# Splitting the attention weights into three bfloat16 parts, and moving the score steps nine places forward, in the dilated attention of a two-layer early-fusion network

## The chip, the core and the metric

The program runs on one core of one Trainium2 chip. A core has a matrix engine (TensorE, PE in the profile; its weight loads are PEld), a vector engine (VectorE, DVE), an activation engine (ScalarE, ACT), a general engine (GpSimd, POOL) and a queue engine that starts transfers (SyncE, SP). Each runs its own list of instructions in order, and they wait for each other by semaphores. The metric is the device time of one execution in microseconds (us).

## What is computed

32 images of 274 tokens (196 patches, a class token and 77 text tokens) and 128 channels pass through an image transformer, an attention layer, a mixture of experts, a dilated attention and a second mixture of experts. The change is in the dilated attention, which the reference writes so (cut; `OFFSETS` are 0 to 32 and 48, 64, 96, 128, 192, 256, which makes 39, with 8 heads of 16 channels):

```python
j = pos[None, :] - deltas[:, None]
valid = j >= 0
kg = k[:, :, jc]; vg = v[:, :, jc]                      # key and value of the token o places back
km = kg * (1.0 + scale_embed)[None, None, :, None, :]
scores = jnp.einsum('bhnd,bhond->bhon', q, km) / math.sqrt(HD)
scores = scores + eff_pb.T[None, :, :, None]
attn = jax.nn.softmax(jnp.where(valid, scores, -jnp.inf), axis=2)
out = jnp.einsum('bhon,bhond->bhnd', attn, vg) * if_gain
gate = jax.nn.sigmoid(x @ W_gate + b_gate)
return out_flat * gate @ W_out + b_out
```

So each token looks at 39 earlier tokens, one for each offset, and the softmax goes over the offsets.

## The kernel before

The function is `dilated_phase`. Channels stand on the 128 partitions and the 274 tokens along them. For each image the work is:

- **yT, qkv.** TensorE turns the normed image and multiplies it by four weights; ScalarE copies q, k, v and the gate out of one PSUM bank (`GB`, L1684 and L1771 to L1776).
- **sc**, 10 rounds. VectorE multiplies q with four shifted windows of k at once (L1873, tile `PR`, four buffers), and TensorE adds the products up over the channels of each head (L1699) into three banks `SB`, where (offset, head) stands on the partitions. The first round is preceded by three small products that set the mask (L1691).
- **mx, mred, mT, minus.** VectorE takes the maximum of the three banks (L1881 to L1884), TensorE and VectorE reduce it over offsets (L1706, L1888, L1713), ScalarE copies it (L1780), TensorE subtracts it (L1718), and ScalarE writes the exponentials to the float32 tile `AT` (L1789).
- **sum, rec, spread.** TensorE sums the exponentials (L1725), VectorE takes the reciprocal (L1894), TensorE spreads it over the channels (L1732), ScalarE copies it to `R` (L1785), GpSimd multiplies it with the gate (L1814).
- **pv**, one for each of the 39 offsets. TensorE spreads the row of weights of one offset over the 16 channels of each head: a product of `spread`, whose entries are 0 and 1, with `AT` (L1742, three banks `BB` in turn). VectorE multiplies it with the shifted v (L1905, tile `AV`, five buffers of four offsets). GpSimd adds four such results to one (L1804, L1807, L1810), and TensorE adds this one to the bank `AB` (**add**, L1667). From the ninth group of four on, fewer columns are computed (242, then 146).
- **gated, proj.** VectorE multiplies with `R` (L1910), TensorE multiplies by the output weights (L1750), and VectorE adds the result to the image (L1914).
- **st, rs, z** are the statistics and the norm of later images on VectorE (L1845 to L1856, `rs` once for four images), and **bias** an addition on GpSimd (L1818).

The order of each engine is made by `plan`. The 39 pv steps of each image are the ruler: each other step has a position on it, and stands right behind the pv of this position. Image g runs its own pv, sum, spread, add and proj; between them stand the sc, mx, mred, mT and minus steps of image g + 1 and the yT and qkv steps of image g + 2. VectorE has the ten sc rounds at the positions 1, 3, 5, 7, 10, 12, 14, 16, 19 and 21 (the table `SC`), TensorE four positions later; mx is at 25, mred at 28 on VectorE and 29 on TensorE, mT at 32, minus at 35; qkv at 17, 19, 21 and 23, proj at 14, z at 16, st at 33.

The bank `GB` serves yT, qkv, mred, mT, sum, spread and proj. `general` makes TensorE wait, before each of them, until the one before it has been copied out. TensorE can be at most three pv steps ahead of VectorE, for it has three banks `BB`.

## Time and profile before

| | us |
|---|---|
| median of 3 runs (5224.16 to 5227.99) | 5225.93 |
| the profiled execution | 5212.87 |
| its span | 5211.0 |
| PE busy | 4009.8 (77%) |
| DVE busy | 3553.8 (68%) |
| ACT busy | 2044.0 (39%) |
| POOL busy | 2362.2 (45%) |

The dilated attention lies in the span from about 3402 us to about 4660 us. The shares above are means over all phases; in this phase PE and DVE are both busy for most of the time and the DMA engines for 2%. A busy share counts an instruction from its start to its modelled end. TensorE's instructions overlap, so what one costs its queue is read from the starts of two neighbours. A float32 product stands in the trace as two weight loads and two MATMUL records, a bfloat16 product as one of each.

### The profile page before, as it was taken

The numbers are of one execution on the slowest core, as the hardware profiler recorded it, in microseconds if no ns is written. First come the engines' busy times: TensorE is split into PE (matmuls) and PEld (weight loads), VectorE is DVE, ScalarE is ACT, GpSimd is POOL, SyncE is SP. The second block draws the span as 40 slices with busy tenths as digits, with TensorE's granted clock in tenths as the row PEclk, the third lists the DMA queues.
The fourth block names the chain that finished last, engine by engine and source line by source line (L and its number), as shares of the span: only waits on it lengthen the run. The fifth ranks groups of instructions, "written<-read, shape, count | busy, mean of one in ns | idle before, by whom it ended". The sixth has DMA issues, their size and how long they took to land. (4 is left out here: it accounts for less than half of the span.)

```text
span 5211.0 us, 98262 instructions
## 1 busy us (share of the span) xinstructions
PE 4009.8 (77%) x31045; PEld 2928.0 (56%) x31045; DVE 3553.8 (68%) x11340; ACT 2044.0 (39%) x4899; POOL 2362.2 (45%) x2960
## 2 busy tenths in 40 slices
PE   8588888888888606888847797869999999973660
PEld 8466666666666503444434796546666666652550
DVE  3777777777777656777746434768888888875332
ACT  1366666666666504556535464311111111100220
POOL 2333333333333212222217566626666666657547
PEclk9799999999999857889978898979999999985785
DMA  6222232222222122222251222220000000021332
GB/s 205 80 77 74 72 85 71 78 76 77 79 72 77 34 74 60 63 67 60 64 172 52 68 71 63 74 68 5 4 5 4 5 4 5 4 61 56 104 106 77
DMA packets 378455, 332.93 MB, mean 64 GB/s; under 512 B 149377, under 2 KB 326993, under 8 KB 375393
## 3 DMA queue, kind: packets, MB, share of 16 engines
q1 hardware_dynamic: 355489, 284.65, 19.7%
q0 software_dynamic: 20224, 41.00, 2.7%
q8 instruction: 258, 4.23, 0.3%
q14 instruction: 244, 2.00, 0.1%
q10 hardware_dynamic: 2240, 1.05, 0.1%
HBM read 208.37 MB, written 116.52 MB: 62 GB/s over the span
## 5 line engine op out<-in xcount | busy, mean ns | idle before, releaser
L1742 PE MATMUL dil_ps<-dil_AT,dil_spread 128*128 128x274 f32 (+9 forms) x2496 | 706.6, 395 | 45.8 <-DVE dil_AV L1905 42.5
L615 DVE TENSOR_REDUCE vit_Mx<-vit_ps 128x2 f32<-128x394 f32 x1024 | 553.4, 564 | 133.4 <-PE vit_ps L358 95.6
L1804 POOL TENSOR_TENSOR dil_AV<-dil_AV 128x548 f32<-128x548 f32 (+8 forms) x288 | 402.4, 1397 | 464.3 <-DVE dil_AV L1905 459.8
L490 ACT ACTIVATE vit_PR<-vit_ps 128x394 f32<-128x394 f32 x1024 | 493.3, 497 | 297.3 <-PE vit_ps L371 245.0
L533 POOL CAST vit_parts<-vit_qk 128x197 bf16<-128x197 f32 x256 | 83.0, 355 | 1075.8 <-ACTq L482 1046.6
L1742 PEld LDWEIGHTS dil_ps<-dil_AT,dil_spread 128*128 128x128 f32 x2496 | 427.3, 191 | 251.5 <-issue 132.0
L1905 DVE TENSOR_TENSOR dil_AV<-dil_ps,dil_vpad 128x274 f32<-128x274 f32 (+9 forms) x1248 | 473.9, 410 | 120.0 <-PE dil_ps L1742 104.7
L1873 DVE TENSOR_TENSOR dil_PR<-dil_q,dil_kpad 128x1096 f32<-128x1096 f32 (+5 forms) x416 | 460.8, 1127 | 3.5 <-ACT dil_kpad L1771 3.1
L358 PE MATMUL vit_ps<-vit_KS,vit_QS 96*128 96x197 bf16 x2048 | 360.3, 260 | 102.2 <-DVE vit_Mx L615 72.7
L615 DVE TENSOR_REDUCE att_Mx<-att_ps 128x1 f32<-128x274 f32 x768 | 317.5, 439 | 141.6 <-PE att_ps L358 122.6
L941 POOL DMA_INDIRECT moe_zs<-moe_Z,moe_slot x276 | 266.0, 964 | 242.5 <-DVE moe_slot L1303 159.3
L371 PE MATMUL vit_ps<-vit_QS,vit_KS 99*128 99x197 bf16 x2048 | 345.0, 256 | 24.4 <-ACT vit_PR L490 5.3
L490 ACT ACTIVATE att_PR<-att_ps 128x274 f32<-128x274 f32 x768 | 279.5, 399 | 179.3 <-PE att_ps L371 158.3
L1810 POOL TENSOR_TENSOR dil_AV<-dil_AV 128x274 f32<-128x274 f32 (+4 forms) x320 | 323.3, 1010 | 25.1
L969 POOL DMA_INDIRECT moe_Z<-moe_ys,moe_slot x276 | 263.5, 955 | 103.2 <-issue 82.3
L358 PE MATMUL att_ps<-att_KS,att_QS 96*128 96x274 bf16 x768 | 233.6, 313 | 62.6 <-DVE att_Mx L615 41.1
L358 PEld LDWEIGHTS vit_ps<-vit_KS,vit_QS 96*128 96x128 bf16 x2048 | 164.2, 100 | 187.1 <-DVE vit_Mx L615 119.1
L371 PE MATMUL att_ps<-att_QS,att_KS 99*128 99x274 bf16 x768 | 228.0, 307 | 52.0 <-ACT att_PR L490 42.5
L533 POOL CAST att_parts<-att_qk 128x274 bf16<-128x274 f32 x64 | 24.7, 416 | 518.3 <-ACTq L482 518.3
L371 PEld LDWEIGHTS vit_ps<-vit_QS,vit_KS 99*128 99x128 bf16 x2048 | 172.4, 100 | 144.2 <-issue 111.8
L396 PE MATMUL vit_ps<-vit_PR,vit_VA 128*32 128x197 f32 x4096 | 243.1, 358 | 0.6 <-ACT vit_PR L490 0.4
L1174 ACT ACTIVATE moe_hid<-moe_ps,moe_Wb 128x128 f32<-128x128 f32 (+1 forms) x460 | 143.9, 389 | 187.6 <-PE moe_ps L1059 187.6
(325 smaller groups left out, 9361.9 us busy)
## 6 DMA issues: line engine op xcount, KB each, us to landing
vit_scr<-vit_parts SPq DMA_DIRECT2D x128, 295.5 KB, 3.8
emb_XI<-in_x SPq DMA_DIRECT2D x16, 1182.0 KB, 8.8
vit_QS<-vit_scr SPq DMA_DIRECT2D x128, 147.8 KB, 2.6
vit_KS<-vit_scr SPq DMA_DIRECT2D x128, 147.8 KB, 2.7
att_scr<-att_parts SPq DMA_DIRECT2D x32, 411.0 KB, 3.9
vit_QS<-vit_scr SPq DMA_DIRECT2D x128, 98.5 KB, 2.5
vit_KS<-vit_scr SPq DMA_DIRECT2D x128, 98.5 KB, 2.5
moe_xs<-moe_zs SPq DMA_DIRECT2D x152, 64.0 KB, 1.8
```

The costliest lines, as they stand in the source:

```text
L358: mm = e.matmul(SB[b][:, i * T:(i + 1) * T], QS[0:96, q, g, h, geo.start[t]:geo.start[t] + P], KS[0:96, q, g, h, :], start=True, stop=True)
L371: mm = e.matmul(SB[b][:, i * T:(i + 1) * T], KS[0:99, q, g, h, geo.start[t]:geo.start[t] + P], QS[0:99, q, g, h, :], start=True, stop=True)
L396: mm = e.matmul(OB[h // 4][SLOT * (h % 4):SLOT * (h % 4 + 1), :], VA[:, q, g, t, h, :], PR[:, (k * J + i) % SLOTS, at:at + T], start=(t == ...
L490: e.activation(PR[:, i % SLOTS, :], SB[b][:, 0:JW], ACT.Exp, scale=HD ** -0.5)\
L615: e.tensor_reduce(Mx[:, g, ts[0]:ts[-1] + 1, h], SB[b][:, 0:JW].rearrange("p (t k) -> p t k", k=T), AX.X, ALU.max).then_inc(sfree[b], 1)
L941: e.indirect_dma_start(zs, bass.IndirectOffsetOnAxis(ap=slot[0:n, t, k:k + 1], axis=0), Z[0:n, s % ZR, t - s * SG, :], None).then_inc(scat ...
L969: e.indirect_dma_start(YG[0:n, g % YGR, i // 2, k, :], None, ys, bass.IndirectOffsetOnAxis(ap=slot[0:n, t, k:k + 1], axis=0))\
L1742: e.matmul(BB[j % BBS][:, c:T], spread[:, FOUR * gr + slot, :], AT[:, g % 2, s, c:T], start=True, stop=True).then_inc(b_ready, 1)
L1804: e.tensor_tensor(pairs[:, :, 0, c:T], pairs[:, :, 0, c:T], pairs[:, :, 1, c:T], ALU.add)\
L1810: e.tensor_tensor(av[:, 0, c:T], av[:, 0, c:T], av[:, 2, c:T], ALU.add).then_inc(quad_ready, 1)
L1873: ins = e.tensor_tensor(buf[:, x:x + n, c:T], qg[:, c:T].unsqueeze(1).to_broadcast([P, n, T - c]), windows(kpad, g % RING, o, n, step, c), ...
L1905: e.tensor_tensor(AV[:, quad % AVS, i % FOUR, c:T], BB[j % BBS][:, c:T], vpad[:, g % RING, at + c:at + T], ALU.mult).then_inc(av_ready, 1)
```

## The change

**Three bfloat16 parts.** `spread` becomes a bfloat16 tile. The exponentials in `AT` (float32) are split into three bfloat16 parts whose sum is the float32 value: ScalarE rounds them (`hi`), GpSimd takes the difference (tile `RT`, step `rest`), ScalarE rounds the difference (`mid`), and GpSimd writes what is then left (`lo`). Each works slab by slab, three slabs for one image. Each pv is then three bfloat16 products into one bank in place of one float32 product, and waits for `lo` of its slab where it waited for the exponentials.

**Nine positions forward.** `EARLY` = 9 is taken from the positions of sc, mx, mred, mT and minus on all engines. On VectorE sc then stands at -8, -6, -4, -2, 1, 3, 5, 7, 10 and 12, where a negative position lies in the image before (31, 33, 35 and 37 of its ruler); mx is at 16, mred at 19 and 20, mT at 23, minus at 26. `rest` is at 28 and `lo` at 32 on GpSimd. yT, qkv, sum, spread, add, proj, z and st keep their positions.

**The load.** `spread` is loaded as float32 into the space of `AV` and copied to bfloat16 by VectorE once.

```diff
--- before.py
+++ after.py
...
     QUADS = -(-NO // FOUR)
-    BBS, AVS, PRS, RING = 3, 5, 4, 3
+    BBS, AVS, PRS, RING, EARLY = 3, 5, 4, 3, 9
     rounds, place = dilated_rounds(OFF)
...
         sel = sb("sel", [P, NO, 32])
-        spread = sb("spread", [P, 4 * FOUR, P])
+        spread = sb("spread", [P, 4 * FOUR, P], BF16)
+        AP3 = sb("AP3", [P, 2, NS, 3, T], BF16)
+        RT = sb("RT", [P, NS, T])
         every = sb("every", [P, 32])
...
         e_ready = signal("e_ready")
+        hi_ready = signal("hi_ready")
...
         r_copied = signal("r_copied")
...
                  (left[:, :], w["left"]), (right[:, :, :], w["right"]),
-                 (spread[:, :, :], w["spread"]), (every[:, :], w["every"]), (minus[:, :], w["minus"]), (pick[:, :, :], w["pick"]),
+                 (AV[:, 0:2, :, :].rearrange("p a b t -> p (a b t)")[:, 0:4 * FOUR * P], w["spread"].rearrange("p a b -> p (a b)")), (every[:, :], w["every"]), (minus[:, :], w["minus"]), (pick[:, :, :], w["pick"]),
                  (Wo[:, :], w["out"]), (bo[:, :], w["b_out"].to_broadcast([P, P]))]
...
                 for i, ev in each(g):
-                    at.setdefault(g * NO + i, []).append(ev)
+                    at.setdefault(max(g * NO + i, 0), []).append(ev)
             out = list(first)
...
-        SC = [1 + 9 * r // 4 for r in range(NR)]
+        SC = [1 + 9 * r // 4 - EARLY for r in range(NR)]
...
                 now += [(SC[r] + 4, ("sc", g + 1, r)) for r in range(NR)]
-                now += [(29, ("mred", g + 1, 0)), (32, ("mT", g + 1, 0)), (35, ("minus", g + 1, 0))]
+                now += [(29 - EARLY, ("mred", g + 1, 0)), (32 - EARLY, ("mT", g + 1, 0)), (35 - EARLY, ("minus", g + 1, 0))]
             if g + 2 < B:
...
             if g + 1 < B:
-                now += [(29, ("mred", g + 1, 0)), (32, ("mT", g + 1, 0)), (35, ("minus", g + 1, 0))]
+                now += [(29 - EARLY, ("mred", g + 1, 0)), (32 - EARLY, ("mT", g + 1, 0)), (35 - EARLY, ("minus", g + 1, 0))]
             if g + 2 < B:
...
                 now += [(SC[r], ("sc", g + 1, r)) for r in range(NR)]
-                now += [(25, ("mx", g + 1, 0)), (28, ("mred", g + 1, 0))]
+                now += [(25 - EARLY, ("mx", g + 1, 0)), (28 - EARLY, ("mred", g + 1, 0))]
             if g % LB == LB - 3 and g + 3 < B:
...
         def pool_events(g):
-            return [(13, ("spread", g, 0)), (20, ("bias", g, 0))]
+            now = [(13, ("spread", g, 0)), (20, ("bias", g, 0))]
+            if g + 1 < B:
+                now += [(37 - EARLY, ("rest", g + 1, 0)), (41 - EARLY, ("lo", g + 1, 0))]
+            return now
...
         dve_order = plan(head, dve_events, [])
-        pool_order = plan([], pool_events, [])
+        pool_order = plan([("rest", 0, 0), ("lo", 0, 0)], pool_events, [])
...
                         if i == 0 or place[OFF[i - 1]][0] != s:
-                            e.wait_ge(e_ready, g * NS + s + 1)
+                            e.wait_ge(lo_ready, g * NS + s + 1)
                         if j >= BBS:
                             e.wait_ge(av_ready, j - BBS + 1)
-                        e.matmul(BB[j % BBS][:, c:T], spread[:, FOUR * gr + slot, :], AT[:, g % 2, s, c:T],
-                                 start=True, stop=True).then_inc(b_ready, 1)
+                        for x in range(3):
+                            mm = e.matmul(BB[j % BBS][:, c:T], spread[:, FOUR * gr + slot, :], AP3[:, g % 2, s, x, c:T],
+                                          start=(x == 0), stop=(x == 2))
+                        mm.then_inc(b_ready, 1)
                     if ev == "add":
...
                                 .then_inc(e_ready, 1)
+                        for s in range(NS):
+                            e.wait_ge(e_ready, g * NS + s + 1)
+                            e.activation(AP3[:, g % 2, s, 0, :], AT[:, g % 2, s, :], ACT.Identity).then_inc(hi_ready, 1)
+                        for s in range(NS):
+                            e.wait_ge(rest_ready, g * NS + s + 1)
+                            e.activation(AP3[:, g % 2, s, 1, :], RT[:, s, :], ACT.Identity).then_inc(mid_ready, 1)
...
                             .then_inc(r_ready, 1)
+                    if ev == "rest":
+                        for s in range(NS):
+                            e.wait_ge(hi_ready, g * NS + s + 1)
+                            if s == 0 and g > 0:
+                                e.wait_ge(lo_ready, g * NS)
+                            e.tensor_tensor(RT[:, s, :], AT[:, g % 2, s, :], AP3[:, g % 2, s, 0, :], ALU.subtract)\
+                                .then_inc(rest_ready, 1)
+                    if ev == "lo":
+                        for s in range(NS):
+                            e.wait_ge(mid_ready, g * NS + s + 1)
+                            e.tensor_tensor(AP3[:, g % 2, s, 2, :], RT[:, s, :], AP3[:, g % 2, s, 1, :], ALU.subtract)\
+                                .then_inc(lo_ready, 1)
                     if ev == "bias":
...
                 e.tensor_copy(leftb[:, :], left[:, :])
+                e.tensor_copy(spread[:, :, :].rearrange("p a b -> p (a b)"),
+                              AV[:, 0:2, :, :].rearrange("p a b t -> p (a b t)")[:, 0:4 * FOUR * P])
                 e.tensor_copy(rightb[:, :, :], right[:, :, :])
...
```

What this does to the order of TensorE is seen behind the mx step of one image. `dil_SM` is mred, `dil_Mx` mT, `dil_mT` minus, `dil_yT` a qkv step, `ident,dil_AV` an add. TensorE before, from the last qkv, at position 23, to behind mred, at 29 (mT and minus follow later, with only pv and add steps between):

```order
L1684 MATMUL dil_ps<-dil_yT,dil_Wqkvg 128x274
L1742 MATMUL dil_ps<-dil_AT,dil_spread 128x250 x2
L1699 MATMUL dil_ps<-dil_PR,dil_sel 32x18
L1699 MATMUL dil_ps<-dil_PR,dil_sel 32x82
L1699 MATMUL dil_ps<-dil_PR,dil_sel 32x146
L1742 MATMUL dil_ps<-dil_AT,dil_spread 128x250
L1667 MATMUL dil_ps<-dil_AV,ident 128x262
L1742 MATMUL dil_ps<-dil_AT,dil_spread 128x250
L1742 MATMUL dil_ps<-dil_AT,dil_spread 128x246 x2
L1706 MATMUL dil_ps<-ident,dil_SM 128x128 x3
L1742 MATMUL dil_ps<-dil_AT,dil_spread 128x246
L1667 MATMUL dil_ps<-dil_AV,ident 128x258
```

TensorE after, from the second qkv, at position 19, to just ahead of minus, at 26:

```order
L1693 MATMUL dil_ps<-dil_yT,dil_Wqkvg 128x274
L1752 MATMUL dil_ps<-dil_AP,dil_spread 128x254 x3
L1715 MATMUL dil_ps<-ident,dil_SM 128x128 x3
L1752 MATMUL dil_ps<-dil_AP,dil_spread 128x254 x3
L1693 MATMUL dil_ps<-dil_yT,dil_Wqkvg 128x274
L1752 MATMUL dil_ps<-dil_AP,dil_spread 128x254 x3
L1676 MATMUL dil_ps<-dil_AV,ident 128x266
L1752 MATMUL dil_ps<-dil_AP,dil_spread 128x254 x3
L1722 MATMUL dil_ps<-ident,dil_Mx 8x128 x3
L1693 MATMUL dil_ps<-dil_yT,dil_Wqkvg 128x274
L1752 MATMUL dil_ps<-dil_AP,dil_spread 128x250 x9
L1676 MATMUL dil_ps<-dil_AV,ident 128x262
```

The steps mred and mT now stand among the qkv steps, which use the same bank `GB`, and one qkv follows mT with nothing between them.

On VectorE, before, from the norm of a later image (`dil_Z`, z, position 16) to the maximum (`dil_SM`, mx, 25); `dil_PR` is a score round, `dil_AV` a pv step:

```order
L1873 TENSOR_TENSOR dil_PR<-dil_q,dil_kpad 128x1096
L1856 TENSOR_SCALAR dil_Z<-dil_X,dil_mv,dil_rs 128x128 x3
L1905 TENSOR_TENSOR dil_AV<-dil_ps,dil_vpad 128x258 x3
L1873 TENSOR_TENSOR dil_PR<-dil_q,dil_kpad 128x3x242
L1873 TENSOR_TENSOR dil_PR<-dil_q,dil_kpad 128x178
L1905 TENSOR_TENSOR dil_AV<-dil_ps,dil_vpad 128x254 x2
L1873 TENSOR_TENSOR dil_PR<-dil_q,dil_kpad 128x146
L1873 TENSOR_TENSOR dil_PR<-dil_q,dil_kpad 128x82
L1873 TENSOR_TENSOR dil_PR<-dil_q,dil_kpad 128x18
L1905 TENSOR_TENSOR dil_AV<-dil_ps,dil_vpad 128x254 x2
L1905 TENSOR_TENSOR dil_AV<-dil_ps,dil_vpad 128x250 x2
L1881 TENSOR_SCALAR dil_SM<-dil_ps,dil_eff 128x274
```

VectorE after, at position 16:

```order
L1936 TENSOR_TENSOR dil_AV<-dil_ps,dil_vpad 128x258
L1912 TENSOR_SCALAR dil_SM<-dil_ps,dil_eff 128x274
L1913 SCALAR_TENSOR_TENSOR dil_SM<-dil_ps,dil_eff,dil_SM 128x274
L1915 SCALAR_TENSOR_TENSOR dil_SM<-dil_ps,dil_eff,dil_SM 128x274
L1887 TENSOR_SCALAR dil_Z<-dil_X,dil_mv,dil_rs 128x128 x3
L1936 TENSOR_TENSOR dil_AV<-dil_ps,dil_vpad 128x258 x3
```

Both now stand between the same two pv steps.

## Rows read from the trace of the kernel before

**Rows 1.** Busy time by stretch: length, PE, PEld, DVE, ACT, POOL, clock, DMA, GB/s.
```profile
4031.53:4056.08 24.55, 23.53 (x172) 14.59 (x170) 23.89 (x42) 2.27 (x5) 16.52 (x13) 1.00 0.03 7
4056.08:4068.42 12.34, 12.24 (x70) 9.54 (x70) 8.88 (x28) 2.91 (x6) 8.32 (x11) 1.00 0.00 1
...
3500.00:4600.00 1100.00, 1055.41 (x6985) 708.58 (x6984) 971.67 (x2019) 150.31 (x319) 721.56 (x638) 0.98 0.02 5
2150.00:2500.00 350.00, 294.10 (x2168) 162.63 (x2167) 259.54 (x871) 210.35 (x564) 85.85 (x137) 0.90 0.25 63
```

**Rows 2.** A group of instructions (count | busy us, mean ns | idle before), 3600 to 4600 us.
```profile
L1905 DVE TENSOR_TENSOR dil_AV<-dil_ps,dil_vpad 128x254 f32<-128x254 f32 (+9 forms) x1036 | 392.6, 409 | 92.9 <-PE dil_ps L1742 87.9
```

**Rows 3.** Order of time in the second half of that image (start, length, engine, line).
```profile
4058.71 0.50 DVE L1881 TENSOR_SCALAR dil_SM<-dil_ps,dil_eff 128x274 f32<-128x274 f32 x1
...
4060.21 1.05 DVE L1905 TENSOR_TENSOR dil_AV<-dil_ps,dil_vpad 128x250 f32<-128x250 f32 x3
...
4061.72 0.56 DVE L1888 TENSOR_REDUCE dil_Mx<-dil_ps 128x24 f32<-128x384 f32 x1 [0.46 <-PE dil_ps L1706]
...
4062.37 1.02 PE L1742 MATMUL dil_ps<-dil_AT,dil_spread 128*128 128x246 f32 x4
...
4063.22 0.49 PE L1713 MATMUL dil_ps<-ident,dil_Mx 128*8 128x128 f32 x3
...
4063.55 0.98 PE L1742 MATMUL dil_ps<-dil_AT,dil_spread 128*128 128x242 f32 x4
...
4064.49 0.67 DVE L1845 BATCH_NORM_STATS2 dil_st<-dil_X 128x6 f32<-128x128 f32 x3
...
4065.20 0.31 DVE L1848 BATCH_NORM_AGGREGATE dil_mv<-dil_st 128x2 f32<-128x6 f32 x3
4065.21 1.55 PE L1718 MATMUL dil_ps<-dil_mT,dil_minus 128*128 128x274 f32 x6
...
4066.59 0.91 PE L1742 MATMUL dil_ps<-dil_AT,dil_spread 128*128 128x146 f32 x6
...
4067.34 0.58 PE L1667 MATMUL dil_ps<-dil_AV,ident 128*128 128x250 f32 x2
...
4067.76 0.86 PE L1742 MATMUL dil_ps<-dil_AT,dil_spread 128*128 128x274 f32 x3
```

**Rows 4.** Order of time on GpSimd and VectorE in the first half of an image.
```profile
4006.62 1.13 POOL L1804 TENSOR_TENSOR dil_AV<-dil_AV 128x532 f32<-128x532 f32 x1 [1.98 <-DVE dil_AV L1905]
4006.90 2.00 DVE L1873 TENSOR_TENSOR dil_PR<-dil_q,dil_kpad 128x1096 f32<-128x1096 f32 x1
...
4007.82 1.69 POOL L1810 TENSOR_TENSOR dil_AV<-dil_AV 128x266 f32<-128x266 f32 x1
4009.50 0.54 DVE L1914 TENSOR_TENSOR dil_X<-dil_ps,dil_X 128x384 f32<-128x384 f32 x1
...
4014.00 1.27 DVE L1856 TENSOR_SCALAR dil_Z<-dil_X,dil_mv,dil_rs 128x128 f32<-128x128 f32 x3
```

**Rows 5.** The plain attention: TensorE in order of time, then two groups on GpSimd.
```profile
2302.04 0.28 PE L371 MATMUL att_ps<-att_QS,att_KS 99*128 99x274 bf16 x1
...
2302.39 0.28 PE L358 MATMUL att_ps<-att_KS,att_QS 96*128 96x274 bf16 x1
...
L536 POOL TENSOR_TENSOR att_rest<-att_qk,att_parts 128x274 f32<-128x274 f32 x34 | 23.4, 711 | 0.0
L542 POOL TENSOR_TENSOR att_parts<-att_rest,att_parts 128x274 bf16<-128x274 f32 x34 | 22.0, 668 | 1.4
```

**Rows 6.** The start of the phase in order of time.
```profile
3416.71 0.57 DVE L1835 CAST dil_rightb<-dil_right 16x822 bf16<-16x822 f32 x1
...
3457.97 1.43 ACT L1789 ACTIVATE dil_AT<-dil_ps,dil_eff 128x274 f32<-128x274 f32 x3
...
3460.45 1.25 PE L1684 MATMUL dil_ps<-dil_yT,dil_Wqkvg 128*128 128x274 f32 x2 [0.67 <-ACT dil_vpad L1771]
```

More of the change, by code:

```diff
@@ L1543, in dilated_phase @@
         e_ready = signal("e_ready")
+        hi_ready = signal("hi_ready")
+        rest_ready = signal("rest_ready")
+        mid_ready = signal("mid_ready")
+        lo_ready = signal("lo_ready")
         r_copied = signal("r_copied")
```

## The prediction

> **What bounds the kernel now.** I began with the busy time by stretch. In the dilated attention TensorE is busy for 96% and VectorE for 88% of 1100 us, and the DMA engines for 2% [rows 1], so the phase is a contest of two engines that takes turns. Cut one image in two and this shows. Up to pv position 22, while the ten score rounds run, VectorE is busy for 23.89 of 24.55 us: it sets the pace. From 22 on TensorE is busy for 12.24 of 12.34 us and VectorE for only 8.88: TensorE sets it [rows 1]. The two make 36.9 us for an ordinary image; each fourth image has the rs step besides, in the first stretch. The waits of VectorE's pv confirm it: 87.9 us in 1000, or about 26.6 images (1036 pv, 39 each), all for TensorE's pv product [rows 2].
>
> The prices then come from the order of time, by starts. TensorE: three float32 products of 274 columns take 1.38 us (4065.21 to 4066.59), 0.46 each; two pv of 246 columns 0.85 (4062.37 to 4063.22); three of 146 columns 0.75; an add 0.42 (4067.34 to 4067.76); a turn of three tiles 0.33 (4063.22 to 4063.55) [rows 3]. VectorE: mx 1.50 (4058.71 to 4060.21), mred 0.56 behind a wait of 0.46, a pv 1.05 / 3 = 0.35, st 0.67 + 0.31 = 0.98 [rows 3], z 1.27, proj 0.54 [rows 4].
>
> **The change: the products.** A bfloat16 product of 274 columns with 128 columns of weights starts every 0.117 us (four starts from 2302.04 to 2302.39), weight loads included [rows 5]. Three are 0.35 us where one float32 product was 0.46. A pv has 249 columns on average (274 down to 246 in the first 32 steps, then four of 242 and three of 146), so it goes from 0.42 to 0.32, and TensorE saves 0.10 x 1248 = 125 us in all. This is the size of the purse, not the gain: in the first stretch VectorE sets the pace, and VectorE's pv is untouched. Under the old order the saving would count for the 17 pv of the second stretch: 1.7 us an image.
>
> **The change: nine positions forward.** This decides, for it moves the boundary. VectorE's score rounds now stand at 31 to 37 and 1 to 12, so the stretch set by VectorE is 31 to 12 (21 positions), and the one left to TensorE is 13 to 30 (18 positions). What falls into the latter is not what fell there before: all four qkv (before, one), proj, and z on VectorE right behind mx.
>
> TensorE's stretch, from the start of VectorE's pv 13 to its pv 31. TensorE arrives with proj, an add and a round of sc (0.7 + 0.4 + 0.6) standing ahead of it, of which its lead of three banks hides about half: 1.0 left. Then 15 pv x 0.33 = 4.95; four qkv x 0.46 = 1.84; four adds x 0.43 = 1.7; mred and mT 0.66; minus 1.38; the last sc round 0.4, an estimate (it has three offsets of at most 146 columns, and three pv of 146 columns take 0.75); the first pv of the next stretch 0.3. Sum 12.2 us, about what the old stretch takes: the cheaper products pay for the steps that moved in. To this come three stalls that the old order does not have:
> - mx and z together hold VectorE for 1.50 + 1.27, and a pv 0.35: 3.1 us in which TensorE may do three pv, two qkv and one add, 2.35 us. Stall 0.8.
> - mred stands between two qkv and all use one bank. A user of the bank waits for the copy out of it: TensorE idle 0.67 behind the copy of vpad [rows 6], and VectorE's mred came 0.46 late and takes 0.56 [rows 3]. One pv (0.33) lies between. Stall 0.7.
> - the last qkv stands right behind mT. Stall 0.7 (the same row of rows 6).
>
> Together 2.2 us. I take 14.4 us for this stretch, against 12.34.
>
> VectorE's stretch: 24.55, less z 1.27, less proj 0.54, less 0.6 (one pv fewer, and three of them of 146 columns), plus st 0.98, less 0.5 of the 0.66 us in which VectorE now idles [rows 1], since TensorE comes sooner. 22.6 us. Then GpSimd.
>
> **The change: the split.** It adds six GpSimd operations of 0.711 and 0.668 us an image; the plain attention does the same split [rows 5]. Four us more, on an engine that is busy for 66% [rows 1]; itself no bound. But they collide: a half sum on GpSimd began at 4006.62 and took 1.13, a score product on VectorE was issued at 4006.90 and took 2.00, which is 0.85 until GpSimd had ended and 1.15 of its own; the next GpSimd operation came at 4007.82 and took 1.69, again over when VectorE's was [rows 4]. The one that comes second waits for the whole of the other. The Trainium skill says so too (SBUF, State Buffer, section "Who interferes with whom"): a VectorE instruction with two SBUF inputs contends with a GpSimd instruction that reads SBUF, and whoever issues first holds the port for the whole instruction. By that rule the trace agrees, and the six new operations can hold VectorE back wherever they meet a score round.
> Bounds: 0 if GpSimd always yields, 6 x 0.69 = 4.1 us an image if each delays VectorE by its length. `rest` becomes ready about 1 us behind minus and runs on into the rounds at 31 to 37, `lo` lies in them. In between, VectorE has two pv (0.7 us), which don't collide and fit one such operation. I take 1.3 us, one and a half collisions of the size in rows 4 (0.85): near the low end. ScalarE's six copies are hidden; it is idle for 86% of the phase [rows 1].
>
> Per image: 22.6 + 1.3 + 14.4 = 38.3, against 36.9: 1.4 us more, by 30 images 42 us.
>
> **Once.** The copy of `spread`: 2048 columns against 822 that took 0.57 us [rows 6], some 1.4 us. At the first image the chain exponentials (over at 3459.40), hi, three rests, mid, lo stands ahead of pv 0, and the last gate product (3460.45) waits behind mid on ScalarE: about 3 us. In the last image there are no score rounds, and TensorE sets all 39 pv: 3.9 us saved, and some 1 in the image before. Net 0.
>
> **The sum.** 5212.87 + 42 = 5255 for the profiled execution. That one lies 13 us below the median of the runs, 5225.93, so against the median it is 5268.
>
> **Rivals.**
> 1. *The saving comes through.* The stalls fold into waits that are there anyway, GpSimd yields, and TensorE's stretch shortens as it would in the old order: 1.7 x 31 + 4 = 57 us less, 5169. For it: VectorE's whole work is about 32.8 us of 36.9 [rows 1], so there is room. Against it: the four qkv, proj and z move into the stretch where room lacks. With no stall and no collision my own sum gives 22.6 + 12.2 = 34.8, 2.1 us less an image, 5163; so this rival is also the low end.
> 2. *The chain is late.* Between minus (26) and pv 0 lie ScalarE's exponentials and hi, GpSimd's three rests, its sum of the seventh group of four (1.8 to 3.5 us), mid, and three lo. From position 31 VectorE needs four rounds x 1.15, eight pv and st, 8 us; GpSimd's 1.4 + 1.8 + 2.1 must share with 4.6 us of rounds, 9.9 us one after the other. If they do not interleave, TensorE stands before pv 0 for 2 us or more: 3.4 x 30 = 102, 5328. From the point where lo ends behind VectorE's pv 36 it decides.
> 3. *The clock falls.* TensorE's work shrinks by a tenth; where it was busy for 84% its granted clock was 0.90, here 0.98 [rows 1] (means of the two levels, 2.4 and 1.2 GHz). A tenth on 14.4 us adds 1.4 an image, 5310.
> 4. *The parts cost what the float32 product did*, if the short products don't stream from one bank to the next: 0.10 x 18 more an image, 5322. Rows 5 speak against it.
>
> **Chances.** My sum (slower by 10 to 80 us) 0.48; rival 1 with all between it and -10 us 0.26; a wash, within 0.2% (10 us, about what a measurement can tell from no change) 0.10; rivals 2 to 4 together 0.16. Range 5165 to 5340; that of the likeliest case alone 5236 to 5306. Faster 0.26, same 0.10, slower 0.64.
>
> **What would show it.** PE busy in the phase falls by some 100 us. The pv group has 3744 records with starts 0.117 apart at 274 columns. VectorE's pv waits for TensorE stay or grow, between positions 16 and 30. In order of time: mx and z in a row, TensorE idle before the pv behind them, and idle <-ACT before the last qkv; score rounds of 2 us more often at 31 to 37. A first image no more than 5 us later. My sum is wrong if the stretch 13 to 30 takes under 12.5 us, if score rounds stay at their mean, or if TensorE waits at pv 0.

## The result and the profile after

The changed kernel takes 5331.26 us (median of 4 runs, 5310.47 to 5333.49), the kernel before 5225.05: 1.0197 times as long by the means of the runs, with a 95% interval of 1.0169 to 1.0224. Slower was forecast, but by 42 us; it is 106 us.

All of it lies in the dilated attention. From its first to its last instruction this phase took 1258.0 us before and takes 1364.1 after, 106.1 more. The two profiled executions differ by 120.6 us; 14.5 of these lie in the image transformer, whose code is the same, and are a difference between executions (the runs of the kernel before alone lie between 5209 and 5239 us).

Busy time by stretch in the changed kernel. The columns are those of [rows 1] (length, busy time of PE, PEld, DVE, ACT and POOL, granted clock, DMA share, GB/s). The first three rows are one image from the start of VectorE's pv 13 to its pv 31, from there to pv 0 of the next image, and on to its pv 13; the last row answers to the phase row of [rows 1].

```profile
4122.30:4136.74 14.44, 12.81 (x91) 9.12 (x88) 9.65 (x27) 5.34 (x12) 8.30 (x11) 1.00 0.03 10
4136.74:4146.83 10.09, 7.16 (x51) 3.18 (x53) 8.75 (x18) 1.30 (x3) 10.01 (x9) 0.75 0.01 2
4146.83:4163.11 16.28, 16.04 (x147) 8.65 (x147) 13.96 (x24) 0.80 (x2) 11.53 (x11) 0.84 0.00 1
3500.00:4600.00 1100.00, 941.18 (x7393) 553.20 (x7393) 873.61 (x1876) 199.82 (x457) 812.14 (x747) 0.90 0.02 4
```

VectorE, which was to set the pace from position 31 to 13, is idle for 3.7 of these 26.4 us. In the second row GpSimd is the engine that is busy throughout (10.01 of 10.09 us), and the granted clock of TensorE is 0.75 there and 0.84 in the next: it alternates between its two levels. Over the whole phase 23% of the time is at 1.2 GHz, where it was 7%.

Who waited for whom in the changed kernel, 3600 to 4600 us (total, times, longest). The second and third rows are new.

```profile
DVE dil_AV L1936 <- PE dil_ps L1752: 178.9, 197, 1.7
...
PEld dil_ps L1752 <- POOL dil_AP L1843: 52.2, 25, 3.4
PE dil_ps L1752 <- POOL dil_AP L1843: 37.2, 25, 3.0
...
PE dil_ps L1693 <- ACT dil_mT L1791: 13.7, 24, 0.6
DVE dil_Mx L1919 <- PE dil_ps L1715: 10.8, 24, 1.7
PE dil_ps L1693 <- DVE dil_Mx L1919: 10.0, 24, 0.4
```

VectorE's pv waited for TensorE for 87.9 us [rows 2] and now waits for 178.9. Once in each image TensorE waits for the last part of the split (L1843, `lo`): its weight load, which comes first, for 52.2 / 25 = 2.1 us, and the product itself for 37.2 / 25 = 1.5 us. The load begins to wait while TensorE still works on the product ahead of it, so 1.5 us is the time in which TensorE stands.

The groups that answer to the terms of the forecast, in the same window (L1752 pv on TensorE, L1904 score rounds, L1936 pv on VectorE, L1838 rest, L1843 lo):

```profile
L1752 PE MATMUL dil_ps<-dil_AP,dil_spread 128*128 128x250 bf16 (+9 forms) x2835 | 456.5, 289 | 119.0 <-DVE dil_AV L1936 81.4 <-POOL dil_AP L1843 37.2
L1904 DVE TENSOR_TENSOR dil_PR<-dil_q,dil_kpad 128x1096 f32<-128x1096 f32 (+5 forms) x316 | 353.0, 1135 | 0.8
L1936 DVE TENSOR_TENSOR dil_AV<-dil_ps,dil_vpad 128x254 f32<-128x254 f32 (+9 forms) x946 | 352.5, 408 | 179.6 <-PE dil_ps L1752 178.9
...
L1838 POOL TENSOR_TENSOR dil_RT<-dil_AT,dil_AP 128x274 f32<-128x274 f32 x75 | 79.4, 1083 | 0.0
L1843 POOL TENSOR_TENSOR dil_AP<-dil_RT,dil_AP 128x274 bf16<-128x274 f32 x74 | 75.1, 1039 | 0.0
```

The two GpSimd operations took 0.711 and 0.668 us in the plain attention [rows 5]; here they take 1.08 and 1.04 in the mean. This mean is made of two kinds: of each three `rest` the first takes 1.76 us and the other two 0.70 and 0.82, and of each three `lo` the first takes 1.74 and the others 0.68. The score rounds have hardly changed: 1135 ns, where they had 1122 in the kernel before:

```profile
L1873 DVE TENSOR_TENSOR dil_PR<-dil_q,dil_kpad 128x1096 f32<-128x1096 f32 (+5 forms) x342 | 377.4, 1122 | 0.0
```

The end of one image in order of time, in the changed kernel:

```profile
4096.22 1.42 DVE L1904 TENSOR_TENSOR dil_PR<-dil_q,dil_kpad 128x1096 f32<-128x1096 f32 x1
...
4096.44 3.10 POOL L1838 TENSOR_TENSOR dil_RT<-dil_AT,dil_AP 128x274 f32<-128x274 f32 x3
...
4098.89 0.67 PE L1708 MATMUL dil_ps<-dil_PR,dil_sel 128*32 128x274 f32 x8
...
4099.25 1.45 DVE L1904 TENSOR_TENSOR dil_PR<-dil_q,dil_kpad 128x1096 f32<-128x1096 f32 x1
...
4099.50 2.11 POOL L1821 TENSOR_TENSOR dil_AV<-dil_AV 128x492 f32<-128x492 f32 x1
...
4101.07 0.55 PE L1752 MATMUL dil_ps<-dil_AP,dil_spread 128*128 128x146 bf16 x3 [1.21 <-DVE dil_AV L1936]
4101.25 1.51 DVE L1904 TENSOR_TENSOR dil_PR<-dil_q,dil_kpad 128x1096 f32<-128x1096 f32 x1
...
4101.55 1.14 PE L1708 MATMUL dil_ps<-dil_PR,dil_sel 128*32 128x274 f32 x8
4101.69 1.64 POOL L1827 TENSOR_TENSOR dil_AV<-dil_AV 128x246 f32<-128x246 f32 x1
...
4103.13 1.37 DVE L1904 TENSOR_TENSOR dil_PR<-dil_q,dil_kpad 128x1096 f32<-128x1096 f32 x1
4103.30 3.08 POOL L1843 TENSOR_TENSOR dil_AP<-dil_RT,dil_AP 128x274 bf16<-128x274 f32 x3
4104.42 0.30 DVE L1936 TENSOR_TENSOR dil_AV<-dil_ps,dil_vpad 128x146 f32<-128x146 f32 x1
...
4105.11 0.87 PE L1752 MATMUL dil_ps<-dil_AP,dil_spread 128*128 128x274 bf16 x3 [1.02 <-POOL dil_AP L1843]
4105.91 0.20 PEld L1708 LDWEIGHTS dil_ps<-dil_PR,dil_sel 128*32 128x32 f32 x8 [0.44 <-issue]
4105.91 1.14 PE L1708 MATMUL dil_ps<-dil_PR,dil_sel 128*32 128x274 f32 x8
4106.02 0.45 DVE L1936 TENSOR_TENSOR dil_AV<-dil_ps,dil_vpad 128x274 f32<-128x274 f32 x1 [1.30 <-PE dil_ps L1752]
...
4107.89 0.44 DVE L1936 TENSOR_TENSOR dil_AV<-dil_ps,dil_vpad 128x274 f32<-128x274 f32 x1 [1.42 <-PE dil_ps L1752]
```

GpSimd has no pause from 4096.44 on, and both halves of the sum (2.11 and 1.64 us, where the half sum that began ahead of a round in [rows 4] took 1.13) are held by score rounds. `lo` starts at 4103.30, its first slab is there at about 4105, and VectorE is through with its pv 38 at 4104.7. Then pv 0 and the next round run at half clock: 0.87 and 1.14 us for what takes 0.5 and 0.67 at 2.4 GHz.

In this image the clock did not fall in the wait for `lo`. It is at 2.4 GHz until 4100.9 and at 1.2 GHz from there to 4111.1: the round of TensorE at 4098.89 takes 0.67 us and that at 4101.55 already 1.14. Ahead of the fall TensorE stood for VectorE twice, 0.74 us up to 4098.02 and 1.21 us up to 4101.07, and the fall lies in the second; the wait for `lo` (1.02 us up to 4105.11) began 3 us later, inside the half clock.

### The profile page after: what moved, and what is told of

Its sections match the earlier page's. It is cut to its first block and busy times, and to the rows that moved or that the text cites. A ratio compares the mean times of both kernels' runs of the same rounds, so it can differ in the third digit from the quotient of the medians.

```text
span 5331.7 us, 101174 instructions
## 1 busy us (share of the span) xinstructions
PE 3988.5 (75%) x32293; PEld 2821.6 (53%) x32293; DVE 3532.3 (66%) x11341; ACT 2112.7 (40%) x5091; POOL 2532.8 (48%) x3152
## 3 DMA queue, kind: packets, MB, share of 16 engines
q10 hardware_dynamic: 2240, 1.05, 0.1%
## 5 line engine op out<-in xcount | busy, mean ns | idle before, releaser
L1752 PE MATMUL dil_ps<-dil_AP,dil_spread 128*128 128x274 bf16 (+6 forms) x3744 | 598.6, 289 | 149.3 <-DVE dil_AV L1936 97.2
L1936 DVE TENSOR_TENSOR dil_AV<-dil_ps,dil_vpad 128x274 f32<-128x274 f32 (+9 forms) x1248 | 464.8, 409 | 246.3 <-PE dil_ps L1752 233.5
L1752 PEld LDWEIGHTS dil_ps<-dil_AP,dil_spread 128*128 128x128 bf16 x3744 | 327.5, 102 | 473.4 <-DVE dil_AV L1936 167.9
L1904 DVE TENSOR_TENSOR dil_PR<-dil_q,dil_kpad 128x1096 f32<-128x1096 f32 (+5 forms) x416 | 462.1, 1131 | 4.4 <-ACT dil_kpad L1782 3.1
L1827 POOL TENSOR_TENSOR dil_AV<-dil_AV 128x274 f32<-128x274 f32 (+4 forms) x320 | 299.0, 934 | 25.1
L1708 PE MATMUL dil_ps<-dil_PR,dil_sel 128*32 128x274 f32 (+5 forms) x2496 | 239.6, 451 | 2.5 <-DVE dil_PR L1904 2.4
```

The lines of the kernel that those rows point to most:

```text
L1752: mm = e.matmul(BB[j % BBS][:, c:T], spread[:, FOUR * gr + slot, :], AP3[:, g % 2, s, x, c:T], start=(x == 0), stop=(x == 2))
L1827: e.tensor_tensor(av[:, 0, c:T], av[:, 0, c:T], av[:, 2, c:T], ALU.add).then_inc(quad_ready, 1)
L1904: ins = e.tensor_tensor(buf[:, x:x + n, c:T], qg[:, c:T].unsqueeze(1).to_broadcast([P, n, T - c]), windows(kpad, g % RING, o, n, step, c), ...
L1936: e.tensor_tensor(AV[:, quad % AVS, i % FOUR, c:T], BB[j % BBS][:, c:T], vpad[:, g % RING, at + c:at + T], ALU.mult).then_inc(av_ready, 1)
```

## Experiments

The steps of pv are numbered as before. "Phase us" is the time from the first to the last instruction of the dilated attention, and "at 1.2 GHz" the share of it at the lower clock, both from the profiled execution. The last two columns are stretches, means over images 5 to 28 from one start of VectorE's pv to another; "31 to 13" is that from pv 31 to pv 0 of the next image and that from pv 0 to pv 13 added up. All run times are medians with the kernel before on the same chip.

| version | us | ratio to before (95%) | phase us | at 1.2 GHz | pv 13 to 31 | 31 to 13 |
|---|---|---|---|---|---|---|
| before | 5225 | | 1258.0 | 0.07 | 17.4 | 20.6 |
| changed | 5331 | 1.0197 (1.0169 to 1.0224) | 1364.1 | 0.23 | 14.8 | 26.5 |
| order only | 5282 | 1.0115 (1.0097 to 1.0133) | 1314.6 | 0.06 | 16.3 | 23.4 |
| products only, old order | 5163 | 0.9882 (0.9866 to 0.9899) | 1192.4 | 0.07 | 16.1 | 19.8 |
| products only, new order | 5213 | 0.9984 (0.9971 to 0.9996) | 1246.2 | 0.09 | 14.7 | 22.9 |
| changed, lo ahead | 5291 | 1.0129 (1.0112 to 1.0146) | 1319.7 | 0.10 | 14.7 | 25.2 |
| changed, qkv ahead | 5296 | 1.0141 (1.0124 to 1.0158) | 1330.8 | 0.22 | 13.6 | 26.7 |
| both ahead | 5254 | 1.0058 (1.004 to 1.0076) | 1290.0 | 0.13 | 13.7 | 25.2 |
| changed, filler | 5298 | 1.0132 (1.0115 to 1.0148) | 1328.5 | 0.10 | 14.7 | 25.4 |
| split by slab | 5222 | 0.9993 (0.9982 to 1.0003) | 1252.6 | 0.07 | 13.9 | 23.8 |
| two parts, EARLY 4 | 5169 | 0.989 (0.9871 to 0.991) | 1200.8 | 0.14 | 12.9 | 23.2 |
| two parts, EARLY 2 | 5192 | 0.993 (0.9914 to 0.9946) | 1217.4 | 0.10 | 15.2 | 21.6 |

**The order alone.** The kernel before with only the nine positions.

```diff
-        SC = [1 + 9 * r // 4 for r in range(NR)]
+        SC = [1 + 9 * r // 4 - EARLY for r in range(NR)]
...
-                now += [(25, ("mx", g + 1, 0)), (28, ("mred", g + 1, 0))]
+                now += [(25 - EARLY, ("mx", g + 1, 0)), (28 - EARLY, ("mred", g + 1, 0))]
```

> The nine positions alone: float32 products, no split, sc, mx, mred, mT and minus nine positions forward. Theory A (the time is lost in the order's stalls, 1.4 us an image, and behind the late last part of the split with the clock that falls there, some 2.6 us): without the split there is no late part, so the stretch 31 to 12 comes back to about 23 us and the clock to 0.97 or more; the stretch 13 to 30 pays 18 x 0.10 us more than in the changed kernel, about 16.3 us. Per image 39.2, in all about 5270 us. Theory B (the order by itself costs all of it, the split is hidden): slower than the changed kernel by the lost product saving, 5350 us or more.

Measured 5282 us. Theory A: the stretches are 16.3 and 23.4 us, the clock stays up. The order costs 57 us by itself, a little more than I gave it, and theory B is out.

**The lo step two positions ahead.**

```diff
-                now += [(37 - EARLY, ("rest", g + 1, 0)), (41 - EARLY, ("lo", g + 1, 0))]
+                now += [(37 - EARLY, ("rest", g + 1, 0)), (30, ("lo", g + 1, 0))]
```

> The changed kernel with one number changed: the lo step of GpSimd at position 30 (ahead of the sums of the eighth group of four) where it was at 32. Theory A (TensorE stands before pv 0 because lo is late, and the clock falls for it): the wait of TensorE for lo, 89 us in 1000, shrinks to under 20, the share of the phase at half clock from 0.21 to under 0.10, and the stretch 31 to 12 from 26.5 to about 24 us: 5260 us. Theory B (the collisions with the score rounds lengthen this stretch in whatever order they come): no more than 10 us less, 5320.

Measured 5291, 40 us less than the changed kernel where theory A had 71. The wait for lo is gone from the list of waits, and the half clock fell from 23% to 10%. But the stretch 31 to 13 came down to 25.2 and not 24. Two groups of this version, in the same window, say why:

```profile
L1904 DVE TENSOR_TENSOR dil_PR<-dil_q,dil_kpad 128x1096 f32<-128x1096 f32 (+5 forms) x328 | 405.4, 1254 | 0.8
...
L1843 POOL TENSOR_TENSOR dil_AP<-dil_RT,dil_AP 128x274 bf16<-128x274 f32 x77 | 104.6, 1383 | 0.0
```

The score rounds now last 1254 ns in the mean, where they had 1135, and lo 1383 where it had 1039. In this order the GpSimd operations meet the rounds head on and both lose. Both theories held for a part of it.

**The qkv steps ahead.**

```diff
-                now += [(8, ("yT", g + 2, 0))] + [(17 + 2 * x, ("qkv", g + 2, x)) for x in range(4)]
+                now += [(2, ("yT", g + 2, 0))] + [(8 + 2 * x, ("qkv", g + 2, x)) for x in range(4)]
```

> The changed kernel with yT at position 2 and the four qkv at 8, 10, 12 and 14, where they were at 8 and 17 to 23: they leave the stretch that TensorE sets, and mred and mT no longer stand between them in the one PSUM bank. If the stalls are as I priced them, the stretch 13 to 30 falls from 14.8 to about 11.5 us and TensorE's waits for mT's and mred's copies are gone; the late lo stays: about 2.5 us an image less, 5255 us. Rival: VectorE's mx, z and mred set this stretch anyway, and only 1 us an image is won, 5300.

Measured 5296, the rival. The stretch 13 to 31 fell by 1.15 us to 13.6, and not to 11.5. TensorE's two waits of the old list (mT's copy 13.7 us, mred 10.0) are gone, but the last qkv now stands behind proj in the same bank and waits for VectorE there:

```profile
PE dil_ps L1693 <- DVE dil_X L1945: 20.6, 25, 3.1
```

Two other things stand in this stretch that the move doesn't touch. On VectorE mx with z takes 2.69 us from pv 16 to pv 17. On TensorE minus, with the add ahead of it, makes VectorE wait: 2.13 us from pv 26 to pv 27. Both are as in the changed kernel (2.64 and 2.13).

**Both.** The two edits above together.

> lo at position 30 and qkv at 8 to 14 together. If the two losses are separate they add up: 4.8 us an image less than the changed kernel, about 5180 us, under the kernel before (5225). Rival: they share one wait (a shorter stretch 13 to 30 leaves the split less time), and the sum is no better than the better of the two by more than 20 us, 5235.

Measured 5254, 77 us less than the changed kernel; the two alone gave 40 and 35. They add up (75), so they are two losses, but each was smaller than I had it, and the kernel before is not reached.

**The products alone, old order.** `EARLY` = 0; the mid, rest and lo steps are taken out, and:

```diff
-                            e.wait_ge(lo_ready, g * NS + s + 1)
+                            e.wait_ge(hi_ready, g * NS + s + 1)
...
-                            mm = e.matmul(BB[j % BBS][:, c:T], spread[:, FOUR * gr + slot, :], AP3[:, g % 2, s, x, c:T],
+                            mm = e.matmul(BB[j % BBS][:, c:T], spread[:, FOUR * gr + slot, :], AP3[:, g % 2, s, 0, c:T],
```

> The bfloat16 products alone in the old order (EARLY 0). Left out: rest, mid and lo are not computed, and each pv multiplies the first part three times, so the three products stand with their cost and without the chain on GpSimd; hi stays on ScalarE. Theory A (the saving counts where TensorE sets the pace, 17 pv an image): 1.7 us an image less than before, 5168 us, all of it in the stretch 22 to 39. Theory B (less work for TensorE lets its clock fall, as in the changed kernel, and takes the saving back): half-clock share over 0.15 and 5215 us or more.

Measured 5163, theory A: 62 us less, 57 were expected. The stretch from pv 22 to pv 0 fell from 12.3 to 10.7 us, by 1.6 where 1.7 was worked out, and the clock held.

**The products alone, new order.** The same edits with `EARLY` = 9.

> The same in the new order (EARLY 9). Left out as there: rest, mid and lo. If order and products add up: the order alone (5282) less 18 x 0.10 us in 31 images, 5226 us, and the changed kernel's 5331 less this is what the GpSimd part of the split costs, about 105 us. Rival: the clock falls by the lighter products alone, with no late lo; then 5270 us or more at a half-clock share near 0.2.

Measured 5213, and the clock held (0.09), so the rival is out. The products take 69 us off the new order, and the rest, mid and lo steps put 118 us on again: 1364.1 less 1246.2 us of phase. This is the number that I had at 1.3 x 30 = 39.

**The filler.**

```diff
+                        if j >= BBS:
+                            e.wait_ge(av_ready, j - BBS + 1)
+                        if i == 0 and g > 0:
+                            for _ in range(12):
+                                e.matmul(BB[j % BBS][:, 0:T], spread[:, 0, :], AP3[:, (g - 1) % 2, 0, 0, 0:T],
+                                         start=True, stop=True)
...
-                        if j >= BBS:
-                            e.wait_ge(av_ready, j - BBS + 1)
```

The wait for a free bank (`av_ready`) had to move ahead of the new products, and so ahead of the wait for `lo`.

> The changed kernel with 12 bfloat16 products more, whose results nobody reads, ahead of TensorE's wait for lo at pv 0 of each image (1.4 us at full clock, into a bank that pv 0 then overwrites). TensorE waits for lo there for 2.1 us an image anyway. If the half clock behind that wait is a cost of its own: its share falls from 0.23 to about 0.1 and the time by 1.3 us an image, 5290 us. If the clock costs nothing beside VectorE's pace: the same, 5331, or up to 0.5 us an image more.

Measured 5298, 33 us less for 372 products more. The phase row and the wait for lo in this version:

```profile
3500.00:4600.00 1100.00, 953.71 (x7950) 581.75 (x7948) 896.78 (x1926) 204.79 (x468) 845.28 (x766) 0.97 0.02 5
```

```profile
PEld dil_ps L1756 <- POOL dil_AP L1847: 10.0, 13, 0.8
```

rest and lo last as long as in the changed kernel (1084 and 1036 ns). TensorE's idle time before pv 0 is filled, and the stretch from pv 31 to pv 0 stays as long (10.03 us for 10.04). The granted clock of the phase goes from 0.90 to 0.97, that from pv 0 to pv 13 from 0.87 to 1.00, and this stretch from 16.45 to 15.37 us. So the half clock that lasts beyond the wait costs 1.1 us an image beside the wait. It still falls ahead of pv 0 (0.92 from pv 31 to pv 0, where the changed kernel has 0.83), but no longer stays down behind it.

**The split by slab.** Each slab has its own rest, mid and lo; `EARLY` = 4. The cut of the edit shows GpSimd's order; ScalarE's mid of the second and third slab stands at 4 and 24.

```diff
+            now += [(1, ("rest", g, 1)), (8, ("lo", g, 1)), (18, ("rest", g, 2)), (26, ("lo", g, 2))]
             if g + 1 < B:
-                now += [(37 - EARLY, ("rest", g + 1, 0)), (41 - EARLY, ("lo", g + 1, 0))]
+                now += [(36 - EARLY, ("rest", g + 1, 0)), (38 - EARLY, ("lo", g + 1, 0))]
```

> The split slab by slab, and four positions forward in place of nine: only the first slab's rest, mid and lo stand between minus (31) and pv 0 (rest at 32, lo at 34), the second slab's run at positions 1 to 8 and the third's at 18 to 26 of the image itself, before pv 16 and pv 32 need them; mred, mT and minus stand behind all four qkv again. The same arithmetic as the changed kernel. Theory A (the loss is the late chain and the order's stalls, the products save 1.7 us an image): TensorE hardly waits for lo, half-clock share under 0.1, about 5180 us, below the kernel before. Theory B (six GpSimd operations cost their collisions wherever they stand, 1 us an image or more): 5215 to 5240 us.

Measured 5222: 110 us less than the changed kernel with the same arithmetic, and no more than even with the kernel before. Two things were changed at once, the slabs and the positions (four forward and not nine), and no run parts the 110 us between them. With the products alone the old order, no position forward, has 54 us less of phase than nine positions (1192.4 against 1246.2), so the positions may account for up to about half. The wait for lo is 1.2 us in 1000 and the clock is up, as theory A has it; the time is theory B's. The same two groups, and the score rounds of the products alone in the old order (the second fence):

```profile
L1910 DVE TENSOR_TENSOR dil_PR<-dil_q,dil_kpad 128x1096 f32<-128x1096 f32 (+5 forms) x346 | 427.1, 1253 | 0.0
...
L1849 POOL TENSOR_TENSOR dil_AP<-dil_RT,dil_AP 128x274 bf16<-128x274 f32 x80 | 55.1, 688 | 14.1 <-ACT dil_AP L1778 14.1
```

```profile
L1901 DVE TENSOR_TENSOR dil_PR<-dil_q,dil_kpad 128x1096 f32<-128x1096 f32 (+5 forms) x358 | 404.5, 1148 | 0.0
```

This phase is 60 us longer than that of the products alone in the old order, 1252.6 against 1192.4. Over all 416 score instructions VectorE spent 519 us here and 478 there, 41 us more. If they count in full they are 41 of the 60; the two versions differ in the order too, so GpSimd's part of them is not shown by itself. lo takes its 688 ns in all three slabs, so no round holds it; of the three rests the second slab's, at position 1, is held (1.65 us in the mean, the others 0.71).

**Two parts.** hi, and the rest rounded by GpSimd at once; three GpSimd operations an image in place of six, two products a pv. The third part is left out. `EARLY` = 4.

```diff
-                            e.tensor_tensor(RT[:, s, :], AT[:, g % 2, s, :], AP3[:, g % 2, s, 0, :], ALU.subtract)\
-                                .then_inc(rest_ready, 1)
+                            e.tensor_tensor(AP3[:, g % 2, s, 1, :], AT[:, g % 2, s, :], AP3[:, g % 2, s, 0, :],
+                                            ALU.subtract).then_inc(lo_ready, 1)
```

> Two bfloat16 parts in place of three (hi and the rounded rest, which GpSimd writes straight to bfloat16), four positions forward: three GpSimd operations an image at position 32, ahead of the first score round at 36, and two products a pv. Left out: the third part, so the weights carry some 16 bits. Theory A (the chain behind minus and the collisions with score rounds are what the split costs): both are gone, since the chain has one GpSimd operation a slab and no round beside it, and TensorE's stretch is shorter than in the products alone by 17 x 0.10 us: 5225 - 57 - 50 = 5120 us, at most 5150. Theory B (GpSimd's reads cost VectorE as much wherever they stand, or the lighter products only let the clock fall): 5170 us or more.

Measured 5169, ratio 0.989. This version and the next are the only ones that beat both kernels and multiply by the weights themselves, at the price of some bits; the products alone multiply by the first part three times. It misses theory A's 5150 by 19 us and lies on the edge of theory B's range (5170 or more), so it bears out neither. Its phase row:

```profile
3500.00:4600.00 1100.00, 911.96 (x7341) 499.93 (x7339) 1021.91 (x2126) 185.99 (x425) 841.53 (x773) 0.95 0.02 5
```

VectorE is now busy for 93% of the phase and TensorE for 83%. The second 0.10 us a pv that was taken off TensorE found VectorE busy in its place, as these shares suggest. The clock is at 1.2 GHz for 14% of the phase, and VectorE's score instructions took 503 us in all, against 478 with the products alone.

The same with `EARLY` = 2:

> The same two positions forward in place of four: minus at 33, the three GpSimd operations at 34, the first score round at 38. Theory A: the chain (exponentials, hi, one GpSimd operation, some 2.5 us) reaches pv 0 a little late, TensorE waits up to 1 us an image, and z and mx stay further apart: 5120 to 5150 us, within 20 us of the version with four. Theory B (every position less costs as from nine to four, 110 us for five): slower than it by more than 25 us.

Measured 5192, 22 us more than with four positions, between the two theories' lines. Here TensorE never waits for the last part; the rest lasts 1057 ns where it had 769, which fits three operations at 34 that meet the first rounds. The order two positions later also brings z (750 ns for one, where it had 370) behind one of GpSimd's half sums:

```profile
4016.70 1.11 POOL L1818 TENSOR_TENSOR dil_AV<-dil_AV 128x524 f32<-128x524 f32 x1 [1.58 <-DVE dil_AV L1926]
4016.88 2.09 DVE L1877 TENSOR_SCALAR dil_Z<-dil_X,dil_mv,dil_rs 128x128 f32<-128x128 f32 x3
```

z is issued 0.18 us behind the half sum and takes 2.09 us for its three, the 0.93 until GpSimd has ended and 1.16 of its own.

## Why the prediction was wrong

The way was right, the size was not: 106 us where 42 were forecast, 5331 inside the range (5165 to 5340) but near its upper end. By its own steps:

- **The products.** Right in the main. 1.7 us an image in the old order was worked out, 1.6 was measured in that stretch and 62 us in all for 57. Another 0.55 us an image came from pv 0 to pv 22 (25.67 to 25.12), where none was expected.
- **TensorE's stretch, 13 to 30.** 14.4 us forecast, 14.8 measured. The stalls behind GB are 0.57 (mT) and 0.42 us (mred), where I had 0.7 and 0.7. The third stall, behind mx and z, was put at 0.8; in the image of the first row under the result TensorE stands 0.65 us there (up to 4126.86). The sum came out. That each of its terms counts in full is not shown: with qkv ahead three of the four qkv (1.38) and both stalls (0.99) left the stretch and a wait of 0.8 us for VectorE came in, 1.55 less by the sum, and 1.15 was won.
- **VectorE's stretch without the split.** 22.6 forecast, 22.9 measured with the products alone in the new order.
- **The split. This step failed.** It was put at 1.3 us an image, as time for which GpSimd holds VectorE; the delay of GpSimd, and what waits for it, was put at nothing. Measured are 118 us, 3.8 an image, and little of it is VectorE held: its score instructions got 18 us longer in all (470.5 us against 452.9), less than half of the 39 that I had set. The rest came by the path that had no term, through TensorE. Against the products alone in the new order, which have all other steps in the same places, the changed kernel takes 10.04 us for 8.57 from pv 31 to pv 0, 16.45 for 14.36 from there to pv 13, and 14.76 for 14.70 from pv 13 to pv 31. The first difference, 1.5 us, is as long as TensorE stands for `lo` (37.2 / 25 = 1.5). Of the second, 2.1 us, the filler gave back 1.1, which is the half clock that lasts beyond this wait; I did not take the other 1.0 apart.
- **Where the collision fell.** It was there, but it fell on GpSimd: the first rest and the first lo of each image are held by about 1.05 us each, 2.1 us an image, and in the image shown the two halves of the sum between them are held as well. Rows 4 had shown this side too. The sum issued at 4007.82 ended at 4009.51, 0.61 us behind VectorE's round (4008.90) and not with it: it waited for the round and then did its own work. The price was taken from the other case alone.
- **Rival 2** described this, the chain late by 2 us or more with the clock behind it; measured are 1.5 us of standing and 1.1 of clock. I had given rivals 2 to 4 together 0.16. In its text GpSimd's work and the rounds made 9.9 us one after the other where VectorE needed 8: the number that decides stood there, and I took it for the unlikely case since two pv between rounds fit one GpSimd operation. The rows at the end of the image show what happens. The three rests are all but through when the second round begins (4099.25), for two pv and st leave a longer gap there; then GpSimd gets one operation in for each round (4099.50, 4101.69, 4103.30), and the first `lo` is the third of them.
- **Rival 3** had the clock fall because TensorE's work shrinks. It fell, but this is not why: with the lighter products alone the half clock has 9% of the phase, with the late `lo` 23%, and 10% again when the wait is filled. What it does ahead of pv 0 is a part for itself: there it falls in some images without any `lo` too (a granted clock of 0.93 from pv 31 to pv 0 with the products alone, 0.83 in the changed kernel), but only with the late `lo` does it stay down behind pv 0 (1.00 and 0.87 from pv 0 to pv 13).
- **The signs.** Two of the three that were to show the sum wrong came: the score rounds stayed near their mean (1122 and 1135 ns), and TensorE waits at pv 0. TensorE's busy time in the phase fell by 36 us (1173.9 to 1138.2) and not by 100, as its instructions last longer at half clock (1.14 us for 0.67 above); with the products alone in the new order it fell by 112.
- **Once.** The first pv starts 64.6 us into the phase where it was 60.4; 4.4 was forecast, and the copy of `spread` took 1.21 us (1.4). The saving in the last image, put at 3.9 us, did not come: from its pv 0 to the end of the phase it takes 27.3 us where it was 27.4. So once was 4 us and not 0.

Account of the phase, each step taken in the presence of the ones before it: 1258.0, order + 56.6, products - 68.4, split + 117.9, makes 1364.1.

The rule of the Trainium skill that I cited (SBUF, State Buffer, section "Who interferes with whom") names the pair that contends; issue order decides who blocks. The trace agrees that the place decides: the same work costs rounds of 1135 and lo of 1039 ns with `lo` at 32, and 1254 and 1383 with `lo` at 30, where both are held more often.

What stays open: the 1.0 us an image of the split between pv 0 and pv 13, how much of the 110 us of the split by slab is its order, the 14% at half clock in the version with two parts, and how the 22 us between EARLY 4 and EARLY 2 fall on z and on the rest. None of these was taken apart.

## What to carry to other kernels

When work is moved to an engine that is "busy for 66%", add up what that engine must do between the event that makes it ready and the one that needs it, at the pace it has there and not at its pace alone. A chain that crosses three engines can be cut so that only its first piece stands ahead of the first user: the split by slab, with fewer positions forward, did the same arithmetic in 110 us less and TensorE hardly waited for it. And a wait on TensorE can cost twice, once as wait and once as half clock that lasts beyond it; a few useless products in the gap tell the two apart. When a collision is priced, price both sides: who is held, and who waits for the one that is held.

## What the runs showed that I had not expected

- 372 products that nobody reads made the kernel 33 us faster (5331 to 5298), with the granted clock at 0.97 where it was 0.90.
- Over the phase the same six GpSimd operations cost 118, 74 or 60 us more than the products alone, by their place in the order. The 60 is counted from the products alone in the old order, the others from those in the new. With lo at 30 VectorE's score instructions are 65 us longer (517.9 us against 452.9), with lo at 32 only 18.
- A tensor_scalar on VectorE with one tensor as input, in SBUF, is held as well: z takes 342 ns in the mean in the changed kernel and 475 before; in the version with two parts and EARLY 2 it takes 750.
